# A two-layer attention and expert kernel: expert stage in another order, and the shared down projection in three float32r passes throughout

**Profiler page.** How to read it: one execution, slowest core, us unless ns; L and a number is a source line. 1 busy time by engine, 2 the same in 40 slices (tenths; PEclk the granted TensorE clock), 3 DMA queues, 4 the chain that set the end, 5 groups by cost and what they waited for, 6 DMA issues and landing times.

```text
span 459.2 us, 8817 instructions
## 1 busy us (share of the span) xinstructions
PE 427.9 (93%) x3054; PEld 380.9 (83%) x3054; DVE 311.3 (68%) x901; ACT 245.5 (53%) x669; POOL 165.7 (36%) x293
## 2 busy tenths in 40 slices
PE   2999999999999999999999999999998889785997
PEld 1788888899999999999999999999976655564787
DVE  5645576678787878787877766586779636948142
ACT  3464561786868787868676873332254225502020
POOL 3050001545454555555555301021650061897000
PEclk9999999999999999999999999999999999988899
DMA  6820011401010101010000000001999039950002
GB/s 192 214 74 2 1 46 47 156 29 47 2 46 1 47 3 46 1 49 1 0 2 2 0 1 25 13 11 30 340 312 301 11 117 300 284 149 0 1 12 80
DMA packets 41978, 34.45 MB, mean 75 GB/s; under 512 B 6688, under 2 KB 40144, under 8 KB 41936
## 3 DMA queue, kind: packets, MB, share of 16 engines
q1 hardware_dynamic: 41552, 32.85, 25.1%
q0 software_dynamic: 384, 1.05, 0.7%
HBM read 31.80 MB, written 2.10 MB: 74 GB/s over the span
## 4 chain that ended last, share of the span: by engine, by line
PE 87%; DVE 8%; ACT 2%; issue 2%; DMA 1%; POOL 0%; DVEq 0%
PE bank L910 21%; PE bank L912 21%; PE bank L911 21%; PE bank L1068 4%; PE bank L1080 3%; PE bank L1059 3%; DVE GT L1752 2%; PE bank L1309 2%; PE bank L1310 2%; PE bank L1285 2%; PE bank L1110 2%; PE bank L1267 1%; DVE ACTl L1810 1%; DVE OS L1756 1%; PE bank L1298 1%
## 5 line engine op out<-in xcount | busy, mean ns | idle before, releaser
L573 POOL TENSOR_TENSOR arena<-arena,rinv 128x384 f32<-128x384 f32 x64 | 52.9, 827 | 82.2 <-DVE rinv L1550 82.2
L910 PE MATMUL bank<-XTl,WA 128*128 128x512 f32 x128 | 54.4, 425 | 2.6 <-POOL WA L540 1.7
L912 PE MATMUL bank<-XTh,WA 128*128 128x512 f32 x128 | 51.4, 401 | 0.0
L911 PE MATMUL bank<-XTh,WA 128*128 128x512 f32 x128 | 51.3, 401 | 0.0
L739 ACT ACTIVATE PT<-bank 128x256 fp32r<-128x256 f32 x64 | 24.4, 381 | 34.2 <-PE bank L1068 34.2
L1554 DVE TENSOR_TENSOR PT<-bank,PT 128x256 fp32r<-128x256 f32 x64 | 27.2, 425 | 19.7 <-ACT arena L740 19.7
L910 PE MATMUL bank<-WA,XTh 128*128 128x256 f32 x128 | 38.4, 300 | 0.6 <-DVE K L1525 0.6
L911 PE MATMUL bank<-WA,XTl 128*128 128x256 f32 x128 | 35.8, 279 | 0.0
L564 POOL CAST Q<-arena 128x128 fp32r<-128x128 f32 x64 | 18.6, 290 | 47.7 <-PE bank L912 47.6
L912 PE MATMUL bank<-WA,XTh 128*128 128x256 f32 x128 | 35.7, 279 | 0.0
L1542 DVE CUSTOM_DVE_ANT_0 arena<-bank,posm 128x128 f32<-128x128 f32 x64 | 18.1, 283 | 20.9 <-PE bank L912 20.9
(11 more groups left out here) (326 smaller groups left out, 1453.8 us busy)
## 6 DMA issues: line engine op xcount, KB each, us to landing
arena<-in_L_ffn_Wg SPq DMA_DIRECT2D x6, 704.0 KB, 7.8
arena<-in_L_ffn_Wu SPq DMA_DIRECT2D x6, 704.0 KB, 9.7
arena<-in_L_ffn_Wd SPq DMA_DIRECT2D x6, 512.0 KB, 8.1
arena<-in_L_attn_Wq SPq DMA_DIRECT2D x4, 512.0 KB, 6.5
arena<-in_L_attn_Wk SPq DMA_DIRECT2D x8, 256.0 KB, 2.6
arena<-in_L_attn_Wv SPq DMA_DIRECT2D x8, 256.0 KB, 3.3
arena<-in_L_attn_Wo SPq DMA_DIRECT2D x1, 2048.0 KB, 8.2
arena<-in_L_ffn_Wd SPq DMA_DIRECT2D x6, 192.0 KB, 7.5
```

What stands on the lines that cost most here:

```text
L573: pool.tensor_tensor(pr, pr, r[:, :, None].to_broadcast([P, 3, P]), ALU.mult).then_inc(s_p, 1)
L910: pe.matmul(dst, wh, xl, start=start, stop=False)
L911: pe.matmul(dst, wl, xh, start=False, stop=False)
L912: return pe.matmul(dst, wh, xh, start=False, stop=stop)
```

**Old kernel.**

- median of 3 runs: 461.1 us (460.25 to 461.37)
- profiled execution: its time, its span: 461.18 us, 459.2 us
- busy in the span: TensorE, VectorE, ScalarE, GpSimd: 427.9, 311.3, 245.5, 165.7 us
- VectorE busy in 380 to 390, 390 to 400, 400 to 410, 410 to 420, 420 to 430 us: 6.50, 9.93, 4.95, 7.09, 5.18 us
- granted clock in the same stretches: 1.00, 1.00, 0.83, 1.00, 0.66
- the 18 matmuls of the first mm3 down tile begin: 407.65 to 409.74 us
- last product of GpSimd for the small attention: begins at 421.57 us

**Reference program.**

```python
# layer 1 attention: 16 heads of 16, 4 key/value heads; keys of the same batch column, at most 4 of them
scores = jnp.where(causal, einsum('bhqd,bhkd->bhqk', q, k) * scale, -inf)
attn = einsum('bhqk,bhkd->bhqd', softmax(scores), v)
out_attn = attn @ weight_proj.T
...
# layer 1 experts: E = 32, K = 4, F = 176, FS = 704, CAP = 32
probs = softmax(x @ Wr); topw, topi = top_k(probs, K); topw = topw / sum(topw)
shared = silu(x @ Wsg) * (x @ Wsu) @ Wsd
shared = shared * sigmoid(x @ Wse)
xe = zeros((E, CAP, h)).at[sel, posc].add(x[tok] * valid)      # tokens gathered to expert slots
g = silu(einsum('ech,ehf->ecf', xe, Wg)); u = einsum('ech,ehf->ecf', xe, Wu)
ye = einsum('ecf,efh->ech', g * u, Wd)
out = shared.at[tok].add(ye[sel, posc] * (w * valid))
...
x = x + out_attn + out
```

**Modification.** The steps are in another order, and new kinds of step carry what was done in blocks: `split n` makes one pair of high and low parts (7 to 12 for tokens 0 to 511, 0 for the weights, 1 to 6 for tokens 512 to 1023), `mask n` makes two masks, `high n` and `low n` make the parts of three groups' results, `weigh` is the second exponential, `add 7` is the last addition of the shared part. All eight tiles of the shared down projection go through mm3. The small softmax is done in two parts, 3/4 and 1/4 of its rows; the first part's maximum and exponential lie in the router's stretch. The second gathered group is turned into bank 3, and three of the four turns of the attention output no longer wait for the last expert.

```diff
-EXPERT_STEPS = [("shared", (8, 1)), ("table", 0), ("shared", (9, 0)), ("shared", (9, 1)), ("shared", (10, 0)), ("shared", (10, 1)),
-                ("slots", 0), ("up", 0), ("shared", (11, 0)), ("shared", (11, 1)), ("slots", 1), ("up", 1), ("turn", 0),
-                ("slots", 2), ("down", 0), ("turn", 1), ("up", 2), ("down", 1), ("slots", 3), ("turn", 2), ("up", 3),
-                ("down", 2), ("turn", 3), ("slots", 4), ("down", 3), ("parts", 0), ("sd", 0), ("sd", 1),
-                ("up", 4), ("slots", 5), ("sd", 2), ("turn", 4), ("sd", 3), ("down", 4),
-                ("up", 5), ("slots", 6), ("sd", 4), ("turn", 5), ("sd", 5), ("down", 5),
-                ("up", 6), ("slots", 7), ("sd", 6), ("turn", 6), ("sd", 7), ("down", 6), ("mix", 0), ("mix", 1),
-                ("up", 7), ("mix", 2), ("turn", 7), ("mix", 3), ("down", 7)]
+EXPERT_STEPS = [("shared", (8, 1)), ("table", 0)]
+EXPERT_STEPS += [("shared", (q, k)) for q in (9, 10, 11) for k in range(2)]
+EXPERT_STEPS += [("slots", 0), ("slots", 1), ("up", 0), ("slots", 2), ("split", 7), ("up", 1), ("turn", 0), ("split", 8), ("slots", 3),
+                 ("up", 2), ("down", 0), ("split", 9), ("turn", 1), ("split", 10), ("slots", 4), ("up", 3), ("down", 1), ("split", 0),
+                 ("turn", 2), ("split", 11), ("down", 2), ("split", 12), ("turn", 3), ("sd", 0), ("weigh", 0), ("down", 3),
+                 ("split", 1), ("sd", 1), ("split", 2), ("split", 3),
+                 ("up", 4), ("slots", 5), ("split", 4), ("sd", 2), ("split", 5), ("turn", 4), ("split", 6), ("sd", 3),
+                 ("down", 4), ("mask", 0), ("up", 5), ("slots", 6), ("mask", 2), ("sd", 4), ("turn", 5), ("sd", 5), ("down", 5),
+                 ("mask", 4), ("high", 0), ("up", 6), ("slots", 7), ("high", 3), ("low", 0), ("sd", 6), ("turn", 6), ("mask", 6),
+                 ("sd", 7), ("low", 3), ("add", 7), ("down", 6), ("mix", 0), ("mix", 1), ("up", 7), ("mix", 2), ("turn", 7),
+                 ("mix", 3), ("down", 7)]
 AHEAD = 6
...
                 for m, at in enumerate([at0 + 4 * (12800 + N * m) for m in range(3)] + [at_wa, at_wa + 4 * N, at0 + 4 * 27648])]
+        ACThA = [nc.alloc_sbuf_tensor_at(f"ACThA{m}", [P, N // 2], FR, offset=at)
+                 for m, at in enumerate([at0 + 4 * (28672 + N // 2 * m) for m in range(4)]
+                                        + [at_xt + 4 * (C * N + FC * N // 2 + N // 2 * m) for m in range(2)])]
+        ACTlA = [nc.alloc_sbuf_tensor_at(f"ACTlA{m}", [P, N // 2], FR, offset=at)
+                 for m, at in enumerate([at0 + 4 * (12800 + N * m) for m in range(3)] + [at_wa, at_wa + 4 * N, at0 + 4 * 27648])]
         PJh, PJl = (nc.alloc_sbuf_tensor_at(f"PJ{i}", [P, C, D], FR, offset=at0 + 4 * (11776 + C * D * i)) for i in range(2))
...
         SC = region(30720, 512).rearrange("p (f i h j) -> p f i h j", f=2, i=4, h=H1)
-        SCf = region(30720, 512).rearrange("p (x j) -> p x j", j=4)
+        SCr = region(30720, 512).rearrange("p (f x j) -> p f x j", f=2, j=4)
+        SCp = [SCr[:, :, 0:3 * H1], SCr[:, :, 3 * H1:4 * H1]]
         XN2 = region(31744, 2048).rearrange("p (j n) -> p j n", j=NT)
...
             return (0, 2, 3)[j % 3]
+
+        def slots_bank(g):
+
+            return 3 if g == 1 else 1
...
             chain = 0
-            for f in range(2):
-                pool.wait_ge(s_ap, 1)
-                for i in range(4):
-                    j = 2 * i + f
-                    for k in range(i + 1):
-                        v = QS[:, 2 * k + f, 0:QKV].rearrange("p (g n) -> p g n", g=G1)[:, :, None, GW - D1:GW].to_broadcast([P, G1, 4, D1])
-                        p = SC[:, f, i, :, k].rearrange("p (g r) -> p g r", g=G1)[:, :, :, None].to_broadcast([P, G1, 4, D1])
-                        dst = AO[:, j] if k == 0 else pvt[:]
-                        pool.tensor_tensor(dst.rearrange("p (g r d) -> p g r d", g=G1, r=4), p, v, ALU.mult).then_inc(s_pv, 1)
+            for j in range(NT):
+                i, f = j // 2, j % 2
+                pool.wait_ge(s_ap, 1 + j // 6)
+                for k in range(i + 1):
+                    v = QS[:, 2 * k + f, 0:QKV].rearrange("p (g n) -> p g n", g=G1)[:, :, None, GW - D1:GW].to_broadcast([P, G1, 4, D1])
+                    p = SC[:, f, i, :, k].rearrange("p (g r) -> p g r", g=G1)[:, :, :, None].to_broadcast([P, G1, 4, D1])
+                    dst = AO[:, j] if k == 0 else pvt[:]
+                    pool.tensor_tensor(dst.rearrange("p (g r d) -> p g r d", g=G1, r=4), p, v, ALU.mult).then_inc(s_pv, 1)
+                    chain += 1
+                    pool.wait_ge(s_pv, chain)
+                    if k:
+                        pool.tensor_tensor(AO[:, j], AO[:, j], pvt[:], ALU.add).then_inc(s_pv, 1)
                         chain += 1
                         pool.wait_ge(s_pv, chain)
-                        if k:
-                            pool.tensor_tensor(AO[:, j], AO[:, j], pvt[:], ALU.add).then_inc(s_pv, 1)
-                            chain += 1
-                            pool.wait_ge(s_pv, chain)
...
             nc.scalar.activation(sig[:], QS[:, :, QKV + E1], ACT.Exp, scale=-1.0).then_inc(s_e1, 1)
+            act.wait_ge(s_am, 1)
+            nc.scalar.activation(SCp[0], SCp[0], ACT.Exp, scale=SCALE1).then_inc(s_ae, 1)
             silu(3)
...
                         act.wait_ge(s_up, n - 1)
-                    nc.scalar.activation(XE[:, n % 2], pb[1][:, 0:2 * P].rearrange("p (c n) -> p c n", c=C), ACT.Copy).then_inc(s_xe, 1)
+                    nc.scalar.activation(XE[:, n % 2], pb[slots_bank(n)][:, 0:2 * P].rearrange("p (c n) -> p c n", c=C), ACT.Copy).then_inc(s_xe, 1)
                 if what == "up":
...
                     nc.scalar.activation(HTE[0:F1 - P, n % 2, 1], pb[6][0:F1 - P, P:2 * P], ACT.Copy).then_inc(s_ec, 1)
-                if what == "parts":
-                    act.wait_ge(s_am, 1)
-                    nc.scalar.activation(SCf, SCf, ACT.Exp, scale=SCALE1).then_inc(s_ae, 1)
+                if what == "weigh":
+                    act.wait_ge(s_am, 2)
+                    nc.scalar.activation(SCp[1], SCp[1], ACT.Exp, scale=SCALE1).then_inc(s_ae, 1)
+                if what == "split" and n == 0:
                     act.wait_ge(s_sd, 32)
...
                     nc.scalar.activation(SDh[:], SD, ACT.Copy).then_inc(s_sdh, 1)
+                if what == "split" and n >= 7:
                     act.wait_ge(s_sm, len(shared))
-                    for m in range(FC):
-                        nc.scalar.activation(ACTh[:, m], ACTT[m][:, N // 2:N], ACT.Copy).then_inc(s_adh, 1)
-                if what == "down" and n == 5:
-                    act.wait_ge(s_dn, 6)
-                    act.wait_ge(s_sw1, 1)
-                    for i in range(6):
+                    act.wait_ge(s_sr, 9)
+                    if n == 12:
+                        act.wait_ge(s_ps, 2)
+                    nc.scalar.activation(ACThA[n - 7][:], ACTT[n - 7][:, 0:N // 2], ACT.Copy).then_inc(s_adhA, 1)
+                elif what == "split" and n >= 1:
+                    act.wait_ge(s_sm, len(shared))
+                    nc.scalar.activation(ACTh[:, n - 1], ACTT[n - 1][:, N // 2:N], ACT.Copy).then_inc(s_adh, 1)
+                if what == "high":
+                    if n == 0:
+                        act.wait_ge(s_dn, 6)
+                        act.wait_ge(s_sw1, 1)
+                    for i in range(n, n + 3):
                         y_high(i)
...
             slot_table(6)
+            slot_table(7)
             shared_up(8, 0)
-            slot_table(7)
...
                 if g == 0:
-                    pe.wait_ge(s_sw1, 1)
                     pe.wait_ge(s_sm, 9)
+                elif g == 1:
+                    pe.wait_ge(s_sm, 10)
                 else:
-                    pe.wait_ge(s_xe, g)
+                    pe.wait_ge(s_xe, 1 if g == 2 else g)
                 for c in range(C):
-                    ins = pe.transpose(pb[1][:, P * c:P * c + P], XG[:, g, P * c:P * c + P], ident[:])
+                    ins = pe.transpose(pb[slots_bank(g)][:, P * c:P * c + P], XG[:, g, P * c:P * c + P], ident[:])
                 ins.then_inc(s_xtt, 1)
...
                 pe.wait_ge(s_eh, g + 1)
-                if g >= 1:
+                if g == 0:
+                    pe.wait_ge(s_sw1, 1)
+                else:
                     pe.wait_ge(s_ec, g)
...
                     pe.wait_ge(s_x2, j - 2)
-                if j >= 4:
-                    pe.wait_ge(s_sdl, 1)
-                    pe.wait_ge(s_adl, FC)
+                pe.wait_ge(s_sdl, 1)
+                pe.wait_ge(s_adl if j >= 4 else s_adlA, FC)
                 ts = slice(P * (j % 4), P * (j % 4) + P)
...
                     if j < 4:
-                        ins = pe.matmul(pb[down_bank(j)][:, 0:D], ACTT[m][:, P * j:P * j + P], SD[:, m], start=(m == 0), stop=(m == FC - 1))
```

(90 more changed lines are left out.)

**Effect.** The changed kernel takes 445.62 us (445.51 to 447.07, four runs); the kernel before, run beside it, 461.11 us (460.25 to 461.37). The profiled execution has a span of 443.7 us, with a mean granted clock of 0.996 of full speed (0.988 before).

The account below looks back on a forecast made before the run. The prediction took TensorE to bound the expert stage, waiting at times for VectorE's in-order blocks. Its sum was 11 us less, minus about 0.5 us for new half clock: 461.1 - 10.5 = 450.6 us, range 446.5 to 455.5.

Parts of the forecast that it names:

- the main mechanism: Expert stage: cutting up VectorE's blocks removes nearly all of TensorE's 9.1 us hidden-turn waits and about 3 us of half clock.
- the 2 us of the router's stretch: Ahead of the experts: no term given; the count began at the first expert, with the first down tile at about 388.5 us.
- VectorE's work between the first down tile and the first mix: Shared down projection: VectorE about 30 us, TensorE some 28 us; first mix at 419 to 420 us instead of 430.15.
- the products start earlier: Attention products on GpSimd: they start earlier and are not last; no size was given.
- The three passes: Down tiles 0 to 3: about 2.7 to 2.1 us each, some 2 us less, part hidden; 6.6 us more VectorE ahead.
- The tail: End of the kernel, behind the first mix: unchanged but for half a microsecond.
- the 0.5 us that was added for half clock: TensorE: a new half-clock stretch, about 0.5 us taken off the 11 us gain.

**Why the prediction was wrong in size.**

The forecast was 450.6 us, 10.5 us less; the change brought 15.5 us, from 461.1 to 445.6 us. The direction and the main mechanism were right: TensorE's waits behind VectorE's blocks went away. Two steps failed: the 2 us of the router's stretch had no term in the sum, and VectorE's work between the first down tile and the first mix was priced too high. The ledger, by kernels that each hold one part more of the change:

| kernel | us | ratio to before |
|---|---|---|
| before | 461.1 | 1 |
| new router order, tail and all that no other row names; blocks, float32 tiles and late softmax as before | 457.29 | 0.9935 |
| the softmax early as well | 453.33 | 0.9838 |
| the blocks cut up as well | 442.94 | 0.9611 |
| three passes for all eight tiles: the whole change | 445.62 | 0.9675 |

The kernels were measured in three sittings, in which the kernel before took 461.1, 461.3 and (for the second and third row) 460.7 us. The ratios are each to the kernel before in the same sitting, with intervals of 0.0017 to 0.0028 to either side, so that a step of the table is uncertain by 1 to 2 us. The second row's gain is not the router's order and the tail alone: there the stretch from the slot table to the first down tile is 1.7 us shorter than before (35.2 against 36.9 us), and which of the remaining edits did that was not measured.

**The main cause: the blocks cut up.** TensorE had waited for small multiplies of VectorE that stood behind long blocks. The forecast said that these waits, 9.1 us in all, would go, and they did. Cutting the blocks up is worth about 10.5 us (453.33 to 442.94 us, the third and fourth row of the table). These two kernels differ in the blocks and in one thing more: with the blocks, the first down tile stands behind the fourth expert projection and not ahead of it; what that place is worth was not measured by itself. Put back one by one into the changed kernel the blocks cost less, 3.5 us (449.1 us, masks and y_low) and 2.2 us (447.77 us, the ACTl subtractions, which make the low parts for tokens 512 to 1023). With all of them back half clock followed two of the three waits.

**The first step that failed: the router's stretch was left out.** The forecast started its count at the first expert and took the first shared down tile to be at about 388.5 us, as before. It came at 385.92 us. VectorE now makes the second shared product ahead of the positions, and TensorE's 1.6 us wait for it is gone. With that order put back alone the kernel took 447.61 us, 2.0 us more, the wait of 1.57 us was back, and the first down tile came at 388.10 us. The wait was in the trace of before (1.6 us, of the shared projection for that product); the forecast's sum had no term for it.

**The second, a term that was mis-sized: VectorE between the first down tile and the first mix.** The forecast had some 30 us of VectorE there and the first mix at 419 to 420 us, 31 us behind the first tile. The trace has 29.3 us. The masks had been priced at 1.1 us, their mean before. This is the price of an instruction that runs while GpSimd computes: in one execution, that of the kernel with masks and y_low in two blocks again, four masks take 4.48 us beside GpSimd's products and 2.73 us after their end. Six y_low steps took 2.46 us there, with GpSimd done, and 4.16 us before, where the products ran until 422.4 us:

```profile
419.27 4.16 DVE L1756 SCALAR_TENSOR_TENSOR OS<-arena,slot_w,YH 128x256 fp32r<-128x256 f32 x6
```

The transfers of the DMA engines are not the reason: in 415.4 to 419.3 us of the trace before, where four masks take 4.00 us, their share is 0.00. The softmax's first part now comes early, so that the products begin at 378.4 instead of 392.0 us and end at 409.5 instead of 422.4 us, and the last two masks and the six y_low steps no longer meet them:

```profile
410.19 1.26 DVE L1804 SCALAR_TENSOR_TENSOR OS<-arena,slot_w,YH 128x256 fp32r<-128x256 f32 x3
...
411.77 1.40 DVE L1800 TENSOR_SCALAR GT<-FRF,slot_t 128x1024 fp32r<-128x1024 f32 x2
...
413.49 1.26 DVE L1804 SCALAR_TENSOR_TENSOR OS<-arena,slot_w,YH 128x256 fp32r<-128x256 f32 x3
```

These take 3.9 us; at the lengths of before they would take 6.2 us (4.16 and half of 4.00). So an estimate is 2.2 us less just ahead of the first mix, where VectorE is busy without a gap and TensorE waits 0.83 us for it. The forecast noted that the products start earlier and dismissed it, since they are not last. With the blocks as before, the late softmax costs about 4 us (457.29 against 453.33 us), though the products are not last there either. What the early softmax brings once the blocks are cut up was not measured by itself.

The Trainium skill, page "SBUF — State Buffer", section "Who interferes with whom", says that VectorE and GpSimd share a pair of ports, which a VectorE instruction with two SBUF inputs, or one like tensor_scalar in a mode that uses both ports, contends for with GpSimd, while one with at most one SBUF input outside such a mode does not. The traces agree: the masks and y_low steps, whose tensors all lie in SBUF, change their length with GpSimd's work as told above, and the additions of the shared part, which read one of two tensors from PSUM, take 470 to 475 ns in the mean in all kernels here.

**The three passes: right on the wait, wrong on the sign.** The forecast saw a wait of 2 to 3 us at the first down tile behind the six added subtractions, and it is 2.31 us, followed by half clock; yet it entered the three passes as some 2 us of gain, a part of it hidden. A three-pass tile is 0.47 us cheaper than a float32 one (2.32 against 2.79 us), 1.9 us for four. With tiles 0 to 3 in float32 and without the added subtractions the kernel took 442.94 us: this part of the change costs 2.7 us net (445.62 against 442.94 us).

**The tail** was forecast at half a microsecond, and the traces have 0.55 us.

Together: the first down tile 2.6 us earlier than forecast and the stretch behind it 1.7 us shorter put the first mix at 415.2 us instead of 419.5. That is 4.3 of the 5.0 us missed. The rest is the 0.5 us that was added for half clock, and rounding.

**What to carry to other kernels.**

Count waits over the whole program and not from where the change seems to begin: a reordering far ahead shifts all that follows. When an engine is not last, ask what it slows down while it works; here GpSimd's earlier end made the y_low steps a third shorter in the mean (687 to 473 ns) and the masks a tenth (1097 to 978 ns). An operand split that saves 0.5 us a tile on TensorE is no gain if its 6 us of VectorE lie ahead of the first tile: leave the tile in float32, which was 2.7 us faster here, or try to place the subtractions where VectorE is idle, which no run here did.

**What the runs showed of the hardware.**

Half clock (1.2 of 2.4 GHz, a granted clock of 0.5) followed some of TensorE's waits of 2 to 3 us and not others, and not after the same time. After 2.31 us (the changed kernel) the last two thirds of the tile were at half clock, from about 1 us behind the wait's end. After 2.33 us (the ACTl subtractions in one block) and 2.90 us (all blocks, late softmax) it was at half at once, with turns of 0.48 and 0.47 us. After 2.52 us (all blocks, early softmax) the turn still took 0.33 us, and the float32 tile right behind it ran slow, with a granted clock of 0.53 in 399.0 to 402.2 us:

```profile
397.81 1.97 PE L1325 MATMUL bank<-FRF,arena 128*128 128x256 f32 x6
399.57 1.91 PE L1325 MATMUL bank<-FRF,WAF 128*128 128x256 f32 x4
```

where six such matmuls take 1.46 to 1.56 us elsewhere. A wait of 2.13 us came twice. With masks and y_low in two blocks nothing followed it: the turn took 0.33 us, the matmuls behind it 0.28 us, at a granted clock of 1.00. With all blocks back and the softmax early the turn took 0.33 us too, but from 419.2 us, 1.5 us behind the wait's end, the matmuls took 0.42 us:

```profile
418.94 0.28 PE L936 MATMUL bank<-SDh,ACTh 128*128 128x256 f32 x1
419.06 0.37 PE L934 MATMUL bank<-SDl,ACTh 128*128 128x256 f32 x1
419.23 0.42 PE L935 MATMUL bank<-SDh,ACTl 128*128 128x256 f32 x1
```

A wait's length alone did not tell what the clock costs.
